# Spreading the indirect DMAs of an attention and mixture-of-experts kernel between GpSimd's other work

### What is the reference?

```python
xn = layernorm(x)
# attention: 16 heads of 8, causal, softmax over (q k^T / sqrt(8)), then a @ Wp + bp
# feed-forward part, 8 experts with hidden size 352, the best 2 of 8 for each token
shared = (silu(xf @ shared_gate.T) * (xf @ shared_up.T)) @ shared_down.T
probs = softmax(xf @ gate_w.T)
topw, topi = top_k(probs, 2);  topw = topw / (topw.sum(-1) + 1e-20)
comb = zeros(T, 8).at[arange(T), topi].add(topw)
routed = sum over experts e of ffn_e(xf) * comb[:, e]
out = x + attention + shared + routed
```

### Which lines change?

In the attention stage the select for the second and the last diagonal becomes two selects, so a step has four, and behind each stands one scatter from step 14 on; before, a step had three selects with two (none in steps with a split of q or k), one, and one or two scatters behind them. TensorE's waits on `masked` follow the new count. In the expert stage each whole split is cut into its two halves, and one half stands between the two scatters of each of the first 24 blocks; in the other 15 blocks a memset of a new tile `pause` (128 x 512) stands there.

```diff
-        sb("rest_before_even_strips", [P, 4 * S + 2 * NG * S - 4 * 2 * F], F32, ffn)
+        pause = sb("pause", [P, S], F32, ffn)
+        sb("rest_before_even_strips", [P, 3 * S + 2 * NG * S - 4 * 2 * F], F32, ffn)
...
-            def mask_second_and_last(n):
-                diag = probs_by_block[n % 2][:, 0:2].rearrange("p c h w -> p (c h) w")
+            def mask_last(n):
+                diag = probs_by_block[n % 2][:, 0]
                 pool.wait_ge(st_free, used_up("S", n, 7))
                 pool.affine_select(out=diag, in_=diag, compare_op=ALU.is_ge, fill=0.0, base=0,
-                                   pattern=[[0, 2 * HG], [1, P]], channel_multiplier=-1).then_inc(masked, 1)
+                                   pattern=[[0, HG], [1, P]], channel_multiplier=-1).then_inc(masked, 1)
+
+            def mask_second(n):
+                diag = probs_by_block[n % 2][:, 1]
+                pool.affine_select(out=diag, in_=diag, compare_op=ALU.is_ge, fill=0.0, base=0,
+                                   pattern=[[0, HG], [1, P]], channel_multiplier=-1).then_inc(masked, 1)
...
-                elif s > SLOTTED:
-                    scatter_next(2)
+                if s > SLOTTED:
+                    scatter_next(1)
...
                 if s > SLOTTED:
                     scatter_next(1)
-                mask_second_and_last(s)
+                mask_last(s)
+                if s > SLOTTED:
+                    scatter_next(1)
+                mask_second(s)
...
                 if s >= SLOTTED:
-                    scatter_next(2 if s % 4 == 2 else 1)
+                    scatter_next(1)
...
-            every = NBLK // (len(splits) + 1)
+
+            def split_part(i):
+                hi, lo, whole = splits[i // 2]
+                if i % 2 == 0:
+                    pool.tensor_copy(hi, whole).then_inc(shared_high, 1)
+                else:
+                    pool.wait_ge(shared_high, i // 2 + 1)
+                    pool.tensor_tensor(lo, whole, hi.bitcast(F32), ALU.subtract).then_inc(shared_split, 1)
...
                 for k in range(2):
                     pool.indirect_dma_start(y_tok, bass.IndirectOffsetOnAxis(ap=y_rows[:, t, k:k + 1], axis=0),
                                             y_sb[t % 2][:, k, :], None).then_inc(y_st[t % 2], 16)
-                if t == 0:
-                    pool.wait_ge(aT_st, 16 * B)
-                    pool.wait_ge(w_late, 16 * 5)
-                if t % every == 0 and t // every < len(splits):
-                    hi, lo, whole = splits[t // every]
-                    pool.tensor_copy(hi, whole).then_inc(shared_high, 1)
-                    pool.wait_ge(shared_high, t // every + 1)
-                    pool.tensor_tensor(lo, whole, hi.bitcast(F32), ALU.subtract).then_inc(shared_split, 1)
+                    if t == 0 and k == 0:
+                        pool.wait_ge(aT_st, 16 * B)
+                        pool.wait_ge(w_late, 16 * 5)
+                    if k == 0 and t < 2 * len(splits):
+                        split_part(t)
+                    elif k == 0:
+                        first = 2 * len(splits)
+                        if t > first:
+                            pool.wait_ge(paused, t - first)
+                        pool.memset(pause[:], 0.0).then_inc(paused, 1)
...
-                if kb in (1, 3):
-                    pe.wait_ge(masked, 3 * n + 2)
+                if kb == 3:
+                    pe.wait_ge(masked, 4 * n + 2)
+                if kb == 1:
+                    pe.wait_ge(masked, 4 * n + 3)
                 if kb == 2:
-                    pe.wait_ge(masked, 3 * n + 3)
+                    pe.wait_ge(masked, 4 * n + 4)
```

More of the change, by code:

```diff
@@ L303, in attention_moe_kernel @@
             sem(n) for n in ("edn_ld", "w_high", "w_split", "xg_split", "shared_high", "shared_split"))
-        w_late = sem("w_late")
+        w_late, paused = sem("w_late"), sem("paused")
         consts, fill_done, vec_p, stat1, o_half = (sem(n) for n in ("consts", "fill_done", "vec_p", "stat1", "o_half"))
@@ L947, in values @@
                 if kb == 0 and part.start == 0:
-                    pe.wait_ge(masked, 3 * n + 1)
+                    pe.wait_ge(masked, 4 * n + 1)
                     pe.wait_ge(st_free, used_up("v", b))
```

### What did one profiled run look like?

One profiled execution on the slowest core, in us unless ns is written; L12 is line 12 of the kernel. 1 busy time (PEld: TensorE's weight loads), 2 busy tenths in 40 slices (PEclk: granted clock), 3 DMA queues, 4 the chain that ended last, 5 costly groups with the idle time before them and its releaser, 6 DMA issues.

```text
span 531.4 us, 13695 instructions
## 1 busy us (share of the span) xinstructions
PE 501.7 (94%) x4527; PEld 332.9 (63%) x4528; DVE 377.2 (71%) x719; ACT 354.6 (67%) x824; POOL 325.2 (61%) x420
## 2 busy tenths in 40 slices
PE   8999999999999899999899999999988999999995
PEld 3445554554545345454444599888888988877772
DVE  7888889989888597887773375555655655368884
ACT  2598888798687676776667665555555655476672
POOL 6767545445787677785776456666665665575521
PEclk9999999999899898997879999999999999999997
DMA  5556353303035425231111222222212223255652
GB/s 169 179 180 202 122 186 112 104 22 112 22 106 201 154 78 170 89 135 52 32 33 46 62 76 60 64 59 64 64 59 61 68 64 104 75 162 171 178 157 59
DMA packets 55901, 54.68 MB, mean 103 GB/s; under 512 B 8433, under 2 KB 42577, under 8 KB 55601
## 3 DMA queue, kind: packets, MB, share of 16 engines
q1 hardware_dynamic: 50736, 44.12, 26.8%
q0 software_dynamic: 4544, 9.35, 5.3%
q10 hardware_dynamic: 576, 0.62, 0.3%
HBM read 20.77 MB, written 18.68 MB: 74 GB/s over the span
## 4 chain that ended last, share of the span: by engine, by line
PE 80%; ACT 6%; DVE 4%; issue 3%; another core or an unknown queue 2%; ACTq 1%; SPq 1%; DMA 1%; POOL 1%; DVEq 0%; POOLq 0%
PE av_bank L967 15%; PE st_banks L940 15%; PE av_bank L1169 10%; PE mx_pair L1157 4%; PE mx_pair L1155 3%; PE mx_pair L1156 3%; PE mx_pair L914 3%; DVE neg_max L1707 3%; PE mx_pair L924 2%; PE st_banks L839 2%; ACT probs L1368 2%; PE av_bank L982 2%; PE st_banks L855 2%; PE mx_pair L977 2%
## 5 line engine op out<-in xcount | busy, mean ns | idle before, releaser
L1707 DVE TENSOR_REDUCE neg_max<-mx_pair 128x2 fp32r<-128x256 f32 (+3 forms) x256 | 201.1, 819 | 37.8 <-PE mx_pair L924 28.9
L1368 ACT ACTIVATE probs<-st_banks 128x512 f32<-128x512 f32 (+1 forms) x384 | 179.2, 529 | 57.8 <-PE st_banks L940 52.3
L940 PE MATMUL st_banks<-q_st,k_st 32*128 32x384 f32 (+3 forms) x512 | 121.7, 404 | 6.2 <-issue 2.2
L783 POOL DMA_INDIRECT y_tok<-y_sb,y_rows x78 | 77.5, 994 | 68.1 <-ACT y_sb L1481 49.4
L940 PEld LDWEIGHTS st_banks<-q_st,k_st 32*128 32x128 f32 x512 | 61.4, 186 | 86.1 <-ACT probs L1368 54.4
L967 PE MATMUL av_bank<-probs,v_wide 128*18 128x128 f32 (+2 forms) x1272 | 99.8, 407 | 0.0
L914 PE MATMUL mx_pair<-k_st,q_st 31*128 31x256 f32 (+3 forms) x512 | 91.2, 394 | 3.6 <-DVE a_tok L1719 1.8
L685 POOL DMA_INDIRECT sorted_x<-xn_rows,slot_idx x64 | 63.0, 984 | 13.5 <-issue 12.9
L644 POOL TENSOR_SCALAR_AFFINE_SELECT probs<-probs 128x1024 f32<-128x1024 f32 x32 | 34.9, 1092 | 51.3 <-ACT probs L1368 49.9
L1169 PE MATMUL av_bank<-edn,hidT 128*128 (+1 forms) x468 | 59.9, 277 | 4.4 <-ACT y_sb L1481 4.1
L1169 PEld LDWEIGHTS av_bank<-edn,hidT 128*128 128x128 f32 (+1 forms) x468 | 55.2, 191 | 7.9 <-issue 7.9
(11 more groups left out here) (228 smaller groups left out, 900.2 us busy)
## 6 DMA issues: line engine op xcount, KB each, us to landing
sorted_x<-zeros SPq DMA_DIRECT2D x13, 387.0 KB, 3.3
xg<-sorted_x SPq DMA_DIRECT2D x39, 129.0 KB
q_st<-q_hi SPq DMA_DIRECT2D x14, 256.0 KB
k_st<-k_hi SPq DMA_DIRECT2D x14, 256.0 KB
picked<-y_tok SPq DMA_DIRECT2D x14, 256.0 KB, 4.1
egu<-in_e_gu SPq DMA_DIRECT2D x2, 1408.0 KB
x_all<-in_x SPq DMA_DIRECT2D x8, 256.0 KB, 4.0
q_st<-m_sq SPq DMA_DIRECT2D x128, 2.0 KB
```

The lines of the kernel that those rows point to most:

```text
L783: pool.indirect_dma_start(y_tok, bass.IndirectOffsetOnAxis(ap=y_rows[:, t, k:k + 1], axis=0), y_sb[t % 2][:, k, :], None).then_inc(y_st[t ...
L940: ins = pe.matmul(st_banks[:, i % 3, lo:lo + w], k_st[buf][32 * j:32 * j + 32, g, kb * P:(kb + 1) * P], q_st[buf][32 * j:32 * j + 32, g, k ...
L1368: act.activation(dst, src, ACT.Exp, scale=SCALE).then_inc(st_free, 1)
L1707: ins = dve.tensor_reduce(neg_max[:, g, 0, h:h + 2, qb], mx_pair[i % 2][:, :, lo:lo + (qb + 1) * P], AX.X, ALU.max, negate=True)
```

### How fast was the old version?

| what | us |
|---|---|
| median of 3 timed runs | 493.17 (493.02 to 500.42) |
| span of the profiled execution | 531.4 |
| TensorE busy in it | 501.7 (94%) |
| VectorE busy | 377.2 (71%) |
| ScalarE busy | 354.6 (67%) |
| GpSimd busy | 325.2 (61%) |
| scatters to `sorted_x` (L685), 64 | 63.0, 984 ns each |
| scatters to `y_tok` (L783), 78 | 77.5, 994 ns each |
| select of the second and last diagonal (L644), 32 | 34.9, 1092 ns each |
| starts of that select in steps 4, 13 and 31 | 67.57, 139.96, 298.11 |
| clock granted to TensorE from 240 to 270 us | 0.77 of full |

### What did the forecast say?

The prediction took TensorE as the limit most of the time, fed by ScalarE, VectorE and GpSimd. From 493.2 us it took 9 (late expert blocks) and 1 (attention), added 1 (GpSimd's load): near 484 us, 473 to 495 in 8 of 10 cases.

### Did it help?

Slower: a run takes 2.1% more time than it did.

The changed kernel took 503.55 us (median of 4 runs, 501.64 to 509.15) against 494.77 us before (median of 4, 493.02 to 500.42): ratio 1.0212, with a 95% interval of 1.0163 to 1.026. The change makes the kernel about 2% slower.

The account below looks back on a forecast made before the run.

Parts of the forecast that it names:

- Late expert blocks are real and come from four scatters in a row; half of them, 9 us, counted as gain.: Expert stage: about twelve runs of four scatters each delay a block 1.5 us; 18 us in the trace, 9 us counted.
- In the attention stage the adjacent pairs go and one select is added, a gain of 1 us.: Attention stage, steps with scatters (8.8 against 8.0 us before them): separating adjacent scatters, despite one more mask instruction, gains 1 us.
- The masks are used a step later, so their later end is hidden.: Attention stage: masks that end later cost nothing, being used only a step later; no loss counted.
- No term for waits of TensorE in the attention stage, nor for its clock.: Attention stage: the sum held no loss for TensorE waiting on masks or for a lower clock.
- Half a split per block loads GpSimd to 3.3 to 4.0 us against 3.65 us, 1 us lost.: Expert stage: two scatters (2.6 us) plus half a split (up to 1.3 us) per block cost 1 us.
- The strongest way to a slower kernel: the second scatter of a block lands late and holds the copy into `y_sb`, 503 us.: Expert stage: 0.4 us lost in each of 24 blocks while stalls stay, 503 us; chance of a slower kernel 0.04.

### Why was the prediction wrong?

The forecast was 484 us, a gain of 9 us; the change lost about 9 us (503.55 against 494.77 us).

The main cause is that the change loads GpSimd beyond TensorE's pace in the attention stage. A step that also splits q or k for the next batch entry had two scatters and now has four, so GpSimd needs 9.21 us for such a step and 33.0 us for four steps, where TensorE takes 29.2 to 31.1 us with the attention stage of before. The masks come late, and TensorE waits for them: over 16 steps it was idle 6.7 us against 1.2. Behind the waits it also ran at a lower granted clock, and its busy time grew by 2.7 us. The attention part alone took 502.55 us (ratio 1.0209), the expert part alone 493.9 us (ratio 1.0011). Leaving one scatter out of each step with a split, and sending it later, brought 496.1 us (ratio 1.0057). Two memsets of 1.11 us together in the place of that scatter brought the loss back, 502.48 us (ratio 1.0164), and the change's counts of scatters with nothing spread gave 501.15 us (ratio 1.016).

- *Late expert blocks are real and come from four scatters in a row; half of them, 9 us, counted as gain.* This is the step that gave the forecast its sign, and it failed. The trace of before showed every third block 5.13 us behind the one before it, in place of 3.65. With the expert stage left as before and only the attention part of the change made, the trace shows GpSimd issuing six scatters in a row while the down matmuls start 3.61 to 3.65 us apart. The expert part of the change alone, which removes such runs, changed the time by a ratio of 1.0011 (0.998 to 1.0042). The late blocks belonged to one traced execution of 531.4 us, while the kernel's 30 timed runs took 490 to 500 us. To halve a term because the trace is 38 us longer than the timed runs was no safeguard: all of it had to go. What made that execution slow stays open. It is not the late blocks alone: the 16 attention steps with scatters took 139.94 us in it, against 120.64 us in a second trace of the same attention code.
- *In the attention stage the adjacent pairs go and one select is added, a gain of 1 us.* This step failed too, and this is where the 9 us were lost. The prediction looked at which instructions stand side by side and not at how many there are in a step. It added up GpSimd's work per block in the expert stage, but not per step in the attention stage. The diff shows the new count (an `elif` that became an `if`), and the rows of before had the prices: 984 ns for a scatter, and some 1.9 us for a split. The pace to hold this against was misread as well: the prediction took 8.8 us for a step with scatters, which is the pace of the slow execution. Four steps would be 35 us then, and GpSimd's 33.0 us would seem to fit. In the second trace a step takes 7.5 us.
- *The masks are used a step later, so their later end is hidden.* This holds for one mask that comes 1 to 2 us late. It doesn't hold for a backlog that grows over the steps with a split: from 149.0 to 198.5 us the chain of waits of the changed kernel runs through GpSimd alone, and TensorE's weight loads wait up to 1.5 us for one mask.
- *No term for waits of TensorE in the attention stage, nor for its clock.* Of the 8.2 us that 16 steps lost, 5.5 us are idle time of TensorE and 2.7 us longer busy time. At the three worst places the clock in the step behind the waits was 0.85, 0.84 and 0.72, against 1.00, 0.88 and 0.91 with the attention stage of before. With memsets in place of the scatter left out, the 16 steps lost 6.4 us by waiting alone, at an unchanged mean clock of 0.97. So the waits are the main price, and the clock adds to it in some traces.
- *Half a split per block loads GpSimd to 3.3 to 4.0 us against 3.65 us, 1 us lost.* The load was about right, and GpSimd still idles 0.8 us for `y_sb` every second block. Nothing was lost: with this part alone the ratio is 1.0011.
- *The strongest way to a slower kernel: the second scatter of a block lands late and holds the copy into `y_sb`, 503 us.* The time is nearly the measured one, and the mechanism is not. The blocks keep to 3.6 us.

What the 0.6% comes from that the kernel with one scatter less still loses is only argued: it still has three scatters in a step with a split, and TensorE is idle 2.9 us longer in it over the 16 steps than with the attention stage of before. No run put the count back to two with the spreading kept.

### What carries over to other kernels?

When work is moved among the steps of a pipeline, add up the engine's time per step, in the fullest step first: an engine at 61% of the span can be over its limit in half the steps of one stage. "Off the critical path" holds only as long as that sum stays under the pace of the engine it feeds, and once it doesn't, TensorE pays for the waits and, in some traces, for a lower clock on top (5.5 and 2.7 us here). To split such a loss, compare TensorE's idle and busy time over the whole stretch: a window behind a wait also holds the work that the wait put off.

A traced execution that is 7% longer than the timed runs is a different execution. Its pace misleads as its stalls do: a step read from it as 8.8 us took 7.5 us in the second trace. Ask for a second trace, or treat what only it shows as absent until a timed run confirms it.

### What did the runs show of the hardware?

- TensorE can be nearly saturated (busy 96% of the span in the changed kernel) and still drop to the lower clock level: busy 0.85 of 2.0 us, and then more than 6 us at a granted clock of 0.50. In these traces a wait is neither needed nor enough for it. With the attention stage of before the clock was 0.92 in a stretch where TensorE was busy 6.48 of 6.51 us. With one scatter less in a step with a split, TensorE was busy only 6.29 of 7.82 us from 219.74 to 227.56 us, and its clock was 1.00 there and in the next 8.60 us. What decides it stays open.
- An indirect DMA of 128 rows occupies GpSimd for 0.96 to 1.0 us in most cases, whether scatters stand alone or six in a row (the gap ahead of a scatter is mostly 0.17 us behind a select and 0.30 us behind another scatter; one of the six took 1.68 us). The Trainium skill, "Perfetto Trace Analysis", section "DMA Instruction — SWDGE (GPSIMD)", says that the profiler's interval of such a DMA ends when its descriptors are generated, not when the data has moved. The runs agree in so far as the cost to this kernel is GpSimd's time: two memsets of 1.11 us together, which move nothing by DMA, cost it what the scatter did.
